# Attention with scores in two orientations and product-made slot lists in a four-layer decoder

## The diff under test

The scores are computed twice, once with queries on partitions (`s1`, for the maximum alone) and once with keys on partitions (`s2`). The maximum goes into three bfloat16 parts, is transposed by a product (`mT`), and is subtracted from `s2` by products with a constant of -1. Biases and masks are added by products too. The exponential then writes the transposed probabilities directly, and 32 products of 64 by 64 by 64 mix the values. GpSimd makes the masked keys in one operation, ScalarE the normalized input. The pipelines run three tiles per loop round with three buffers and are 8 to 12 steps deep. The slot lists are made by products of a comparison with differences of the counts; the gathers are gone, and the store of the token rows goes into the pass before.

```diff
 attention_pool
+            nc.gpsimd.tensor_tensor(k.kblock[:, buf, :, :], kT, masks, ALU.mult).then_inc(k.kblock_done, 1)
 attention_pe
-            for half in range(2):
-                for j in range(4):
-                    mm = nc.tensor.transpose(k.ps_pT[:, half, j * P:(j + 1) * P],
-                                             k.prob[:, 1 - par, (4 * half + j) * P:(4 * half + j + 1) * P], k.ident)
-        for j in range(4 * half, 4 * half + 4):
-            mm = nc.tensor.matmul(k.ps_o[:, 2 * VW * j:2 * VW * (j + 1)], k.probT[:, b, j * P:(j + 1) * P],
-                                  k.vblock[:, b, j, :, :].rearrange("p b c -> p (b c)"), start=True, stop=True)
+    def query_scores(buf, half, groups):
+        for g in groups:
+            for b in range(2):
+                mm = nc.tensor.matmul(
+                    k.s1[S * b:S * b + S, g % 2, at:at + 2 * S].rearrange("p (h s) -> p h s", h=2),
+                    k.qT[rows, buf, S * b:S * b + S], k.kblock[rows, buf, 2 * half:2 * half + 2, S * b:S * b + S],
+                    start=not added, stop=not added or (groups == high and half == 1), tile_position=(32 * g, S * b))
+    def key_scores(buf, h, groups, first):
+                mm = nc.tensor.matmul(
+                    out, k.kblock[rows, buf, h, S * b:S * b + S], k.qT[rows, buf, S * b:S * b + S],
+                    start=not softmax or (first and h == 0), stop=not softmax, tile_position=place)
+    def less_max(buf, h, groups):
+                mm = nc.tensor.matmul(
+                    out, k.pick_bf[rows, S * h:S * h + S], k.mT[rows, buf, S * b:S * b + S],
+                    start=False, stop=groups == low and h == GH - 1, tile_position=place)
+    def mix(buf, hh):
+        for u in range(2):
+            for b in range(2):
+                mm = nc.tensor.matmul(k.ps_o[S * b:S * b + S, u, S * hh:S * hh + S],
+                                      k.probT[rows, buf, at:at + S],
+                                      k.v9[rows, buf, (HD + 1) * h:(HD + 1) * h + S],
+                                      start=True, stop=True, tile_position=(S * r, S * b))
 attention_act
-            for h in range(GH):
-                nc.scalar.activation(k.kblock[:, 1 - par, h, :], k.ps_k, ACT.Identity, scale=k.key_scale[:, a, h:h + 1],
-                                     bias=k.key_bias[:, a, h:h + 1]).then_inc(k.k_done, 1)
-                nc.scalar.activation(k.prob[:, par, :], k.prob[:, par, :], ACT.Exp).then_inc(k.exp_done, 1)
+            nc.scalar.activation(k.mT[:, b4, :], k.ps_mT, ACT.Copy).then_inc(k.mT_done, 1)
+            nc.scalar.activation(k.xn[:, par, :], stream[:, bass.ds(it * P, P)], ACT.Identity, scale=k.rstd[:, par, 0:1],
+                                 bias=k.nmr[:, par, 0:1]).then_inc(k.xn_done, 1)
+            nc.scalar.activation(k.probT[:, b4, :], k.s2.rearrange("p c n -> p (c n)"), ACT.Exp).then_inc(
+                k.guard_done if name == "L1_xattn" else k.exp_done, 1)
 attention_dve
-                    nc.vector.tensor_tensor(
-                        prob4, prob4 if name in BIASED else heads4,
-                        rowmax.rearrange("p (g h o) -> p g h o", g=GROUPS, o=1)
-                              .broadcast_to([P, GROUPS, GH, S]), ALU.subtract).then_inc(k.sub_done, 1)
+            nc.vector.tensor_reduce(spread, heads, AX.X, ALU.max).then_inc(k.max_raw, 1)
+            nc.vector.tensor_tensor(max_part(k, b3, 1), whole, top_of(k, b3, 0), ALU.subtract).then_inc(k.max_rest, 1)
+            nc.vector.tensor_tensor(max_part(k, b3, 2), max_part(k, b3, 1), top_of(k, b3, 1),
+                                    ALU.subtract).then_inc(k.max_done, 1)
 find_slots
-                        nc.gpsimd.indirect_dma_start(
-                            out=k.rows[:, par, q, :], out_offset=None, in_=k.cum_dram[0:E * TILES, :],
+                for u in range(4):
+                    mm = nc.tensor.matmul(ps[:, g % BANKS, u * P:(u + 1) * P], after[i][0:ROWS, e + u, b, :],
+                                          steps[i][0:ROWS, e + u, :], start=True, stop=True)
+                nc.vector.tensor_scalar(k.row_le[:, g % 2, :, 0:P - 1], bank[:, :, 0:P - 1],
+                                        k.consts[:, C_SLOT + b:C_SLOT + b + 1], None, ALU.is_le).then_inc(k.row_cmp, 1)
+                nc.vector.tensor_reduce(within[:, half * i + e:half * i + e + 4, b], k.row_le[:, g % 2, :, :], AX.X,
+                                        ALU.add).then_inc(k.row_sum, 1)
```

More of the change, by code:

```diff
@@ L35 @@
 GH = HEADS // GROUPS
-VW = 2 * (HD + 1)
 EPS = 1e-5
@@ L310, in positive, with attention_semaphores @@
     return not isinstance(value, int) or value > 0
-def attention_loads(k, sp, name, n):
+NB = 3
+def attention_semaphores(k, new):
+    k.ctx_loaded = new("ctx_loaded")
+    k.loads_passed = new("loads_passed")
+    k.mv_part = new("mv_part")
+    k.mean_done = new("mean_done")
+    k.mv_done = new("mv_done")
+    k.var_done = new("var_done")
+    k.rstd_done = new("rstd_done")
+    k.nmr_done = new("nmr_done")
+    k.xn_done = new("xn_done")
+    k.held_done = new("held_done")
+    k.bias_done = new("bias_done")
+    k.front_psum = new("front_psum")
+    k.mT_done = new("mT_done")
+    k.kT_done = new("kT_done")
+    k.xT_done = new("xT_done")
+    k.kblock_done = new("kblock_done")
+    k.low_rows = new("low_rows")
+    k.first_rows = new("first_rows")
+    k.s1_psum = new("s1_psum")
+    k.max_done = new("max_done")
+    k.max_raw = new("max_raw")
+    k.max_rest = new("max_rest")
+    k.max_guarded = new("max_guarded")
+    k.s2_psum = new("s2_psum")
+    k.exp_done = new("exp_done")
+    k.guard_done = new("guard_done")
+    k.mask_done = new("mask_done")
+    k.yv_psum = new("yv_psum")
+    k.v_raw = new("v_raw")
+    k.v_high_done = new("v_high_done")
+    k.v_low_done = new("v_low_done")
+    k.v_done = new("v_done")
+    k.o_psum = new("o_psum")
+    k.sum_done = new("sum_done")
+    k.inv_done = new("inv_done")
+    k.on_done = new("on_done")
+    k.oT_done = new("oT_done")
+    k.y_read = new("y_read")
+    k.z_stored = new("z_stored")
+    k.z_loaded = new("z_loaded")
+    k.post_sum = new("post_sum")
+    k.post_mv_part = new("post_mv_part")
+    k.post_mean_done = new("post_mean_done")
+    k.post_mv_done = new("post_mv_done")
+    k.post_var_done = new("post_var_done")
+    k.post_rstd_done = new("post_rstd_done")
+    k.post_nmr_done = new("post_nmr_done")
+    k.post_scaled = new("post_scaled")
+    k.post_gained = new("post_gained")
+    k.post_done = new("post_done")
@@ new lines, in depth_of, with mix_back, post_back, upto @@
+def depth_of(name):
+    return {"L1_xattn": 12, "L3_xattn": 10}.get(name, 8)
+def mix_back(name):
+    return 6 if name == "L1_xattn" else 5
+def post_back(name):
+    return {"L1_xattn": 9, "L3_xattn": 7}[name]
+def upto(it, back, ends, count=TILES):
+    if ends is None:
+        return it - back + 1
+    return max(0, min(count, it - back + 1))
+def wait(eng, sem, value):
+    if positive(value):
+        eng.wait_ge(sem, value)
+def fronts(name, it, ends):
+    last = TILES + (1 if name == "L3_xattn" else 3)
+    return it if ends is None else min(last, it)
@@ L330, in step @@
[L330 to L345, removed]
@@ L370, in step @@
[L370 to L377, removed]
+            pool.wait_ge(k.rstd_done, upto(it, 0, ends))
+            if name == "L1_xattn":
+                wait(pool, k.v_raw, upto(it, 3, ends))
+            nc.gpsimd.tensor_tensor(k.nmr[:, par, 0:1], k.negmean[:, par, 0:1], k.rstd[:, par, 0:1],
+                                    ALU.mult).then_inc(k.nmr_done, 1)
@@ new lines, in step @@
+        if name == "L1_xattn" and active(it, 3, ends):
+            buf = (par - 3) % NB
+            if not active(it, 0, ends):
+                pool.wait_ge(k.v_raw, upto(it, 3, ends))
+            nc.gpsimd.tensor_scalar(k.v_high[:, :], k.v_sum[:, buf, :], 0.0, None, ALU.max).then_inc(k.v_high_done, 1)
+            nc.gpsimd.tensor_scalar(k.v_low[:, :], k.v_sum[:, buf, :], 0.0, None, ALU.min).then_inc(k.v_low_done, 1)
+            pool.wait_ge(k.v_high_done, upto(it, 3, ends))
+            pool.wait_ge(k.v_low_done, upto(it, 3, ends))
+            wait(pool, k.o_psum, upto(it, 6, ends))
+            nc.gpsimd.tensor_tensor(values(k, buf), heads_of(k.v_low[:, :]), heads_of(k.v_high[:, :]),
+                                    ALU.add).then_inc(k.v_done, 1)
@@ L563, in attention_act, with add_rows @@
-    tile_pipeline(act, step, depth_of(name))
-def attention_dve(k, dve, name, n):
+    wq, wk, wv, wo = (k.attn_w[:, a, m, :] for m in range(4))
+    cross = name in CROSS
+    softmax = name != "L3_xattn"
+    added = name in MASK_ROWS or name == "L1_attn"
+    swap = softmax
+    low, high = (0, 1), (2, 3)
+    def add_rows(bank, table, c):
+        for b in range(2):
+            r = (b + c) % 2
+            rows = slice(S * r, S * r + S)
+            pick = k.ident if name == "L1_attn" else k.ident_bf
```

(163 more changed lines are left out.)

1021 lines of the change are left out of this document (480 added, 541 removed).

## The computation

```python
xn = layernorm(x)
q, k, v = heads(xn @ Wq), heads(src @ Wk), heads(src @ Wv)   # src: xn or the context
s = einsum('bhqd,bhkd->bhqk', q, k) * scale                  # + causal or relative bias
p = softmax(s)              # L3_xattn: the masked scores themselves, no softmax
x = x + merge(einsum('bhqk,bhkd->bhqd', p, v)) @ Wo + bo
# L1_xattn: NaN guards on scores, probabilities and values; z is reshaped without a
# transpose, there is no Wo; its sum with xn is normalized. L3_xattn normalizes too.
```

## Baseline

| | |
|---|---|
| median of 3 runs | 6541.56 us (6532.02 to 6580.64) |
| profiled execution: its own time | 6565.16 us |
| its span | 6563.4 us |
| granted TensorE clock, mean | 0.81 |
| TensorE busy | 4488.6 us, 68% |
| VectorE busy | 4589.8 us, 70% |
| ScalarE busy | 2845.9 us, 43% |
| GpSimd busy | 1402.9 us, 21% |

### One profiled run, no edit

One profiled execution on the slowest core, in us unless ns is written; L12 is line 12 of the kernel. 1 busy time (PEld: TensorE's weight loads), 2 busy tenths in 40 slices (PEclk: granted clock), 3 DMA queues, 4 the chain that ended last, 5 costly groups with the idle time before them and its releaser, 6 DMA issues. The chain is left out here.

```text
span 6563.4 us, 127822 instructions
## 1 busy us (share of the span) xinstructions
PE 4488.6 (68%) x34853; PEld 3607.5 (55%) x34862; DVE 4589.8 (70%) x14406; ACT 2845.9 (43%) x6537; POOL 1402.9 (21%) x2060
## 2 busy tenths in 40 slices
PE   6877776144777777546777889108868878758888
PEld 5766653032666666424666666105546666647666
DVE  5778989332898788797897776523337767777776
ACT  4656651011665444333666663002226654436642
POOL 1111110375111111100001111077851111220000
PEclk9999987555998555565998999559989988878989
DMA  2000000333000111100000001113430000000000
GB/s 68 0 0 11 10 12 26 79 62 70 0 0 5 19 19 19 19 0 0 0 0 7 10 10 29 41 49 76 74 69 0 0 5 8 9 4 0 0 0 26
DMA packets 336231, 137.79 MB, mean 21 GB/s; under 512 B 179920, under 2 KB 326112, under 8 KB 335792
## 3 DMA queue, kind: packets, MB, share of 16 engines
q1 hardware_dynamic: 295168, 95.63, 6.0%
q0 software_dynamic: 40960, 40.93, 4.0%
HBM read 92.36 MB, written 43.86 MB: 21 GB/s over the span
## 5 line engine op out<-in xcount | busy, mean ns | idle before, releaser
L399 PE MATMUL ps<-vblock,probT 128*128 128x36 f32 x9216 | 1303.0, 292 | 2.8 <-ACT probT L536 2.8
L399 PEld LDWEIGHTS ps<-vblock,probT 128*128 128x128 f32 x9216 | 1283.8, 215 | 11.3 <-issue 8.0
L360 POOL TENSOR_TENSOR rstd<-vareps,half_power 128x1 f32<-128x1 f32 x576 | 316.2, 549 | 3381.8 <-DVE vareps L703 3381.8
L547 ACT ACTIVATE kblock<-ps,key_bias,key_scale 128x128 f32<-128x128 f32 x2304 | 870.3, 475 | 0.0
L443 PE MATMUL ps<-consts,prob 128*128 128x128 f32 x4608 | 772.2, 322 | 8.9 <-issue 3.6
L536 ACT ACTIVATE probT<-ps 128x512 f32<-128x512 f32 x1152 | 643.7, 596 | 154.6 <-PE ps L443 133.4
L417 PE MATMUL ps<-consts,o 128*128 128x128 f32 x512 | 179.1, 350 | 708.6 <-DVE vblock L644 327.7
L443 PEld LDWEIGHTS ps<-consts,prob 128*128 128x128 f32 x4608 | 618.9, 165 | 78.7 <-issue 47.7
L417 PEld LDWEIGHTS ps<-consts,o 128*128 128x128 f32 x512 | 74.0, 145 | 944.9 <-DVE vblock L644 470.1
L554 ACT ACTIVATE prob<-prob 128x1024 f32<-128x1024 f32 x512 | 550.0, 1074 | 81.6 <-DVE prob L761 62.3
L487 PE MATMUL ps<-kblock,qT 32*64 32x256 f32 x9216 | 433.5, 434 | 28.7 <-issue 9.4
(11 more groups left out here) (284 smaller groups left out, 8729.0 us busy)
## 6 DMA issues: line engine op xcount, KB each, us to landing
ctxT<-in_ctxT SPq DMA_DIRECT2D x256, 64.0 KB, 1.9
held<-in_g_w SPq DMA_DIRECT2D x16, 836.0 KB
table<-prob SPq DMA_DIRECT2D x32, 256.0 KB, 2.3
x_dram<-x_res SPq DMA_DIRECT2D x16, 512.0 KB, 6.4
x_res<-x_dram SPq DMA_DIRECT2D x16, 512.0 KB, 7.2
x_res<-in_x SPq DMA_DIRECT2D x8, 512.0 KB, 7.1
x_res<-in_e_w SPq DMA_DIRECT2D x64, 64.0 KB, 1.8
z_dram<-o SPq DMA_DIRECT2D x128, 32.0 KB, 2.5
```

The source lines that it names most:

```text
L360: nc.gpsimd.tensor_tensor(k.rstd[:, par, 0:1], k.vareps[:, par, 0:1], k.half_power[:, 0:1], ALU.pow).then_inc(k.rstd_done, 1)
L399: mm = nc.tensor.matmul(k.ps_o[:, 2 * VW * j:2 * VW * (j + 1)], k.probT[:, b, j * P:(j + 1) * P], k.vblock[:, b, j, :, :].rearrange("p b c ...
L547: nc.scalar.activation(k.kblock[:, 1 - par, h, :], k.ps_k, ACT.Identity, scale=k.key_scale[:, a, h:h + 1], bias=k.key_bias[:, a, h:h + 1]) ...
```

## On the chip

The kernel now needs 14.8% less time.

The kernel after takes 5583.79 us (median of 4 runs, 5575.67 to 5589.59) against 6555.84 us (median of 4 runs, 6532.02 to 6580.64) before. The ratio is 0.8516, with a 95% interval from 0.8478 to 0.8554. The profiled execution took 5589.59 us, its span is 5587.8 us.

A forecast was written before the change was run, and what follows sets the result against it. In the attention stages no engine was taken to work alone; tiles would take 5.3 us with waits. 6542 - 870 - 130 + 60 - 200 = 5400, with one late wait per tile likely: 5450 us, range 4950 to 6150.

The forecast's parts named there:

- What the change removes from VectorE: Attention tiles: the subtraction (1.22 us) and half-partition pairs go; VectorE falls from about 6.5 us in a biased tile to 3.8.
- the 1.22 us subtraction: Attention tiles: VectorE's subtraction, listed first among the work removed from each tile, 1.22 us.
- TensorE at 4.6 us per tile: Attention tiles after the change: score sets, value products, dense products and the rest take 4.6 us of TensorE, an estimate.
- The two score sets: Attention tiles: scores in both orientations take 1.5 us of TensorE, as small products overlap, about nine in flight.
- the value products: Attention tiles: issued four places at a time, they take up to 1.5 us where they cost 2.3.
- 5.3 us per tile with waits, 1.7 us times 512 tiles: Attention outside the guarded stage: a tile takes 5.3 us with waits, saving 1.7 us times 512 tiles, 870 us.
- the 60 us for bias rows: Relative-bias stage: float32 rows added by products cost about 1 us per tile, so 60 us go back.
- The guarded stage, 130 us: Attention stage with value guards: it keeps more VectorE work, so 2 us times 64 saves 130 us.
- Slot lists, 200 us: Slot lists: comparing 48 groups twice plus masks and loads replaces the gathers at about 150 us, 200 us less.
- The way to slower: Every stage: narrow products bring the clock to 0.5, TensorE needs over 8 us per tile, about 6750 us; slower chance 0.08.

## Review

### Why the prediction came out right, and where its terms were off

The prediction gave 5450 us, 4950 to 6150; measured were 5584. The direction and most of the sum held. One reason it gave, work taken from VectorE, was not borne out.

The main cause of the gain is that TensorE is kept supplied. Its idle time per tile fell by 0.8 to 1.2 us in each of the nine attention stages, and that makes about 600 of the 866 us that these stages gained. Before, each softmax tile outside the guarded stage was held at 6.8 to 6.9 us by a round of waits in which no engine was full: TensorE's output product, then residual, outputs and values on VectorE, then TensorE's next transpose after standing idle for 1.3 us (1.5 with a mask). In the new order TensorE has other products to do while VectorE finds the maximum. With one wait for the maximum added at the start of TensorE's step, and not one instruction of work, the kernel took 6338.1 us in place of 5583.8, and the tile of the first stage 6.87 us, as before the change. Part of that was the granted clock, which fell from 1.00 to 0.87 there as TensorE stood idle. Nothing was tried that breaks the round in the kernel before and changes nothing else, and what the third buffer gives was not tried by itself.

The other 270 us or so are TensorE's busy time, which fell although it executes 3.5 times as many instructions. Without a mask (the first stage) it went from 5.5 to 4.7 us per tile, some of it because the granted clock rose from 0.92 to 1.00, and the idle time from 1.3 to 0.4. With a mask (the second stage), 5.27 to 5.16 busy and 1.55 to 0.38 idle: nearly all of the gain there is waiting. With relative bias, 5.27 to 6.50 busy and 1.55 to 0.38 idle: the new work ate the saved wait, and 6.82 us became 6.88.

**What the change removes from VectorE.** The prediction put the 1.22 us subtraction first among what is removed. The subtraction was never taken out alone, but the work next to it was worth nothing: with a shorter maximum in the kernel before (0.6 to 0.7 us less of VectorE per tile) the time was 6544.6 against 6537.1 us, and with 1.22 us more of VectorE per tile in the kernel after it was 5601.5 against 5583.8. Such work lies beside the round of waits before, and beside TensorE now.

**TensorE at 4.6 us per tile.** Measured 4.7. The two score sets were put at 1.5 us and take 1.84, or 1.96 with the products that subtract the maximum, which overlap them; the value products were put at up to 1.5 and take 1.16; the rest was put at about 1.5 and takes 1.6. The reasoning, that small products in different places of the array run side by side, was right and carries the kernel. With the same value products issued one place after another each instruction cost 53 ns rather than 18, and the kernel took 7184 and 7540 us, slower than before the change. The Trainium skill's page "TensorE: Matmul & The Clock Gate", in "Part 3: Packing small matmuls", says that matmuls at different tile positions run concurrently in the array and that a weight load overlaps running matmuls only where its row group differs. The trace agrees with the first: 18, 33 and 53 ns per instruction over four, two and one place. It does not bear out the second as its records stand: with one place at a time, weight loads of 135 ns begin 58 ns apart while products of 218 ns in the same rows are still running.

**5.3 us per tile with waits, 1.7 us times 512 tiles.** This is the term that was too large. Less the 60 us for bias rows the prediction had 810 us for eight stages; measured are 704. The 5.3 us were about right, 5.1 to 5.7 us in the five stages without added rows or guards, and these gained 1.7 to 1.8 us per tile. (The starting point in the second stage was 6.8 us and not 7.1.) What was missing are the added rows: mask rows of 0.4 us in two stages, which the sum had left out, make about 50 us, and the relative-bias rows, put at 1 us, cost 1.8 (TensorE busy 6.50 us per tile, against 4.74 in a tile without such rows), about 50 more. With the latter in bfloat16 the kernel took 5511.0 us, 73 less. The other engines came out lighter than predicted: VectorE at 3.1 us in a tile with a mask (3.8), ScalarE at 2.8 (3.5), GpSimd at 2.3 (3).

**The guarded stage, 130 us.** Measured 163; its tiles went from 10.25 to 7.84 us, and the granted clock of the stage from 0.58 to 0.72. What holds it now, with TensorE at 6.1, VectorE at 5.9 and GpSimd at 5.4 of 7.8 us, was not tested. It moved by 0.2 us with more work on VectorE, so VectorE is near; but TensorE waits longer for GpSimd's key blocks than for the maximum, by its waits from 1930 to 2300 us of the kernel after:

```profile
PE ps L648 <- POOL kblock L465: 52.7, 26, 4.4
...
PE ps L648 <- DVE rowmax L873: 24.3, 19, 1.8
```

**Slot lists, 200 us.** The lists themselves lost 187 us. With them and the old store of the token rows put back the kernel took 5758.2 us, so the two are worth 174. From one attention stage to the next, the two routed layers lost 162.

**What the sum left out.** The stage changes became longer: from the last statistics of one attention to the first of the next, 27 to 30 us became 37, some 34 us over the four such pairs, and about 20 us more elsewhere. Eight to twelve steps of pipeline instead of five to seven, and a barrier with new semaphores per stage, are the likely reason; neither was tested. With this the account closes: 704 + 163 + 162 - 54 = 975 us, and the two profiled executions differ by 976.

**The way to slower.** It was said to be a granted clock of 0.50 in every stage, from narrow products. The clock rose instead, from 0.81 to 0.85. The danger was real all the same: with the value products place by place, three stages ran at the lower clock throughout, and two of them took 11.9 us per tile where the same tile took 7.4 us at a granted clock of 1.00. That the narrow products were the reason was not shown.

### What to carry to other kernels

Before counting the work that a change takes from an engine, look in the waits for a round that two engines form once per tile. Here work outside it was worth nothing, and a wait placed before TensorE's independent products instead of behind them cost 754 us. Small products were cheap here only while neighbours in the queue lay in different places of the array (18 against 53 ns): go round the places, not through them. When TensorE is the limit, count its added products at their width in type, as float32 rows of 512 columns added about four times as much to TensorE's busy time as bfloat16 ones (1.8 against 0.4 us per tile). And check a granted clock of 1.00 against the duration of a product that you know: where the trace has no record of the clock, the row says 1.00.

### What the runs showed of the hardware

The clock of TensorE does not follow its busy share alone. With the value products place by place, TensorE was busy 597 of 600 us in one stage at a granted clock of 0.50, and 332 of 350 us in another stage at 1.00, with the same products but for the context. Ahead of the first the clock had fallen at the stage change, from 1.00 to 0.72 and then 0.50 in two stretches of 20 us where TensorE was busy 18.7 and 14.4, and it did not come back while the stage ran. Ahead of the second TensorE had stood almost idle at 0.50 for about 60 us, and the clock came back to 1.00 within 40 us of that stage's start.

The first stage of that kernel ran at the lower clock as well, from its start to its end, with TensorE busy 677 of 680 us. There the clock's own record is missing, and the durations show it: 421 ns for a dense product that takes 275 ns at 1.00. After the stage change, where TensorE was busy 35 of 41 us, the same products took 275 ns.

The Trainium skill's page "TensorE: Matmul & The Clock Gate", in "What's actually happening", says that throttled is the default and that activity releases the throttle, depending on how busy the array has been. The stage at 1.00 agrees; the two that stayed at the lower clock, busy for 597 of 600 and 677 of 680 us, do not. What decides between them was not tried.
